# Picks of a token sorted by expert, their rows gathered beside the last eight experts, and the ternary weights moved into the second attention

### What is the reference?

```python
def _L0_ffn_ref(hidden_states, gate_weight, gate_up_proj, down_proj, similarity):
    probs = softmax(x @ gate_weight.T)
    top_val, top_idx = lax.top_k(probs, 8)          # 8 different experts of 64 for a token
    top_val = top_val / top_val.sum(-1)
    ...                                             # some picks may be rerouted
    xs = x[tok]                                     # rows sorted by expert
    gu = ragged_dot(xs, gate_up_proj, group_sizes)
    hact = silu(gate) * up
    y = ragged_dot(hact, down_proj, group_sizes)
    return zeros.at[tok].add(y * w[:, None])        # 8 weighted rows for a token

def _quantize(w):                                   # second layer
    gamma = mean(abs(w))
    return clip(round(w / (gamma + EPS)), -1.0, 1.0)
# second feed-forward part: silu(x @ Q(w1).T) * (x @ Q(w2).T) @ Q(w3).T
```

### What does the change do?

The eight picks of a token are sorted by their place in `ys_d`, and so by expert, on VectorE before the expert loop (`spos`, `gidx`); the weights are put in the same order by comparing places. Pick `j` of eight different experts of 64 can't be above expert 56 + j, so its rows can be gathered when that expert is stored. A batch's eight picks of both tiles now share the buffer, one slot for each pick, and a slot is filled for the next batch when `combine` has read it. The ternary matrices are loaded in the second attention, after the last `combine`, into the gather's buffer; their sums run at heads 1, 3, 6 and 7 of its batch 2 (the sum over partitions at head 11), and the rounding at heads 3, 5, 8 and 11 of its batch 3. The expert loop of SyncE is one loop in place of four. The order of norms, splits and first maxima between the two parts is rewritten.

```diff
+            ch.link(dve.tensor_scalar(npos, posi, -1.0, None, ALU.mult))
+            for t in range(TT):
+                ch.mark(dve.max(spos[:, t, :], npos[:, t, :]))
+            ch.settle()
+            ch.mark(dve.tensor_scalar(gidx, spos, -1.0, None, ALU.mult))
+            eight = [P, TT, TOPK, TOPK]
+            ch.link(dve.tensor_tensor(same, bc(spos.unsqueeze(3), eight), bc(npos.unsqueeze(2), eight), ALU.is_equal))
+            ch.link(dve.tensor_tensor(same, same, bc(exps.unsqueeze(2), eight), ALU.mult))
+            ch.link(dve.tensor_reduce(wts, same, AX.X, ALU.add))
...
-            for piece, (lo, hi) in enumerate(((1, 6), (6, 9), (9, 12), (12, E // RING))):
-                with sp.Fori(lo, hi) as i:
-                    for k in range(RING):
...
-                load_ternary(piece)
+            with sp.Fori(1, E // RING) as i:
+                for k in range(RING):
...
-            for r in range(RING):
-                pool.wait_ge(y_st[r], 16 * (E // RING))
...
-            def gather(results):
-                for t in range(TT):
-                    if t >= 2:
-                        pool.wait_ge(M["comb"], t - 1)
+            def gather(sorted_picks):
+                for b in range(B):
                     for j in range(TOPK):
...
+                        highest = E - TOPK + j
+                        if sorted_picks and b == 0:
+                            for n in range(highest - RING + 1 if j == 0 else highest, highest + 1):
+                                pool.wait_ge(y_st[n % RING], 16 * (n // RING + 1))
+                        if b:
+                            pool.wait_ge(M["comb"], TOPK * (b - 1) + j + 1)
+                        results = ys_d[0:(highest + 1) * CAP, :] if sorted_picks else ys_d
+                        for t in range(QT * b, QT * b + QT):
+                            pool.indirect_dma_start(yg[:, t % QT, j, :], None, results, bass.IndirectOffsetOnAxis(ap=gidx[:, t, j:j + 1], axis=0),
...
+                    if lay == 1 and b == 0:
+                        load_ternary()
...
+                            if lay == 1 and b == 2:
+                                if h in SUM_STEPS:
+                                    ternary_sum(SUM_STEPS[h])
+                                if h == SUM_HEAD[1]:
+                                    ternary_means()
+                            if lay == 1 and b == B - 1 and h in TERNARY_STEPS:
...
+                                ternary(TERNARY_STEPS[h])
...
-            for t in range(QT):
-                combine(t)
-            for b in range(LATE):
-                norms(b)
-                first_maxima(*FIRST_STOPS[b][0:2])
-                if b + 1 < LATE:
-                    combine(QT * (b + 1))
-                split1_rest(B + b)
-                split1_low(B + b)
-                first_maxima(*FIRST_STOPS[b][1:3])
-                if b + 1 < LATE:
-                    combine(QT * (b + 1) + 1)
+            combine(0)
+            norms(0)
+            combine(1, 0, 4)
+            split1_rest(B)
+            combine(1, 4, 5)
+            split1_low(B)
+            combine(1, 5, TOPK)
+            norms(1)
+            first_maxima(0, 3)
+            combine(2, 0, 3)
+            split1_rest(B + 1)
+            split1_low(B + 1)
+            first_maxima(3, 6)
+            combine(2, 3, TOPK)
+            norms(2)
+            first_maxima(6, 10)
+            split1_rest(B + 2)
+            split1_low(B + 2)
+            first_maxima(10, NH + LEAD)
```

More of the change, by code:

```diff
@@ L135, in program @@
         w3 = sb("w3", [P, FC, D])
-        w12_raw = view(arena, 16384, 2816).rearrange("p (w c n) -> p w c n", w=2, c=C)
-        below = view(arena, 10752, 2816).rearrange("p (w n) -> p w n", w=2)
+        w12_raw = view(arena, 20480, 2816).rearrange("p (w c n) -> p w c n", w=2, c=C)
+        below = view(arena, 28928, 1408)
         wsums = sb("wsums", [P, 4])
-        gamma = sb("gamma", [P, 3])
         thresh = sb("thresh", [P, 2, 3])
@@ L174, in program @@
         idx_kept = view(arena, 30592, 64).rearrange("p (t j) -> p t j", t=TT)
+        gidx = view(arena, 30656, 64).bitcast(I32).rearrange("p (t j) -> p t j", t=TT)
+        npos, spos = top, posf
+        same = fold[:, 512:1024].rearrange("p (t j i) -> p t j i", t=TT, j=TOPK)
         at[0] = 8192
@@ L249, in program @@
         ctx1_ld, s_st = ([sem(f"{n}{r}") for r in range(2)] for n in ("ctx1_ld", "s_st"))
-        W = {n: sem("w1_" + n) for n in ("ld", "sums", "sum_mm", "ready")}
+        W = {n: sem("w1_" + n) for n in ("ld", "sums", "ready")}
         F = {n: sem("f1_" + n) for n in ("xn", "xnT_mm", "hi", "r", "mid", "lo", "x_mm", "sg", "h", "out_mm", "x")}
@@ L256, in program @@
         w_ld, xs_ld, y_st = ([sem(f"{n}{r}") for r in range(RING)] for n in ("w_ld", "xs_ld", "y_st"))
-        g_ld = [[sem(f"g_ld{r}{half}") for half in range(2)] for r in range(2)]
+        g_ld = [sem(f"g_ld{j}") for j in range(TOPK)]
         O = {n: sem("o_" + n) for n in ("ld", "t_mm", "xsT", "gu_mm", "sg", "h", "y_mm", "y", "st")}
@@ L301, in program @@
         FIRST_HEADS = ((0, 0),) * 5 + ((0, 3), (3, NH + LEAD))
-        FIRST_STOPS = ((0, 0, 0), (0, 3, 5), (5, 9, NH + LEAD))
         LATE = B - 1
@@ L307, in program @@
         LATE_NORM = {8: 0, 9: 1, 10: 2, 11: 3, 12: 4, 13: 5, 14: 6, 15: 7}
+        SUM_HEAD = (2, 11)
+        SUM_STEPS = {1: 0, 3: 1, 6: 2, 7: 3}
+        TERNARY_STEPS = {3: 0, 5: 1, 8: 2, 11: 3}
         PARTS_HEAD = 4
@@ L325, in program @@
                     order += [(b - 1, ("pair", 1, u)) for u in units_of(lay)] + [(b - 1, "attT"), (b - 1, "out")]
+                if lay == 1 and b == 2:
+                    order += [(0, "sum")]
                 if b + 1 < B:
@@ L412, in store_split, with load_ternary @@
                         sp.dma_start(dst, q_parts[:, r, t]).then_inc(s_st[r], 16)
+            def load_ternary():
+                sp.wait_ge(M["comb"], TOPK * B)
+                for w in range(2):
+                    sp.dma_start(w12_raw[:, w], d[f"w{w + 1}"].rearrange("(c p) n -> p c n", p=P)).then_inc(W["ld"], 16)
+                full_rows = FF // P * P
+                sp.dma_start(w3[:, 0:FC - 1, :], d["w3"][0:full_rows].rearrange("(c p) n -> p c n", p=P)).then_inc(W["ld"], 16)
+                sp.dma_start(w3[0:FF - full_rows, FC - 1, :], d["w3"][full_rows:]).then_inc(W["ld"], 16)
             def feed_attention(lay):
@@ L491, in _ @@
             store_split(3)
[L492 to L498, removed]
-            sp.wait_ge(R["passes"], 1)
-            for piece, (lo, hi) in enumerate(((1, 6), (6, 9), (9, 12), (12, E // RING))):
-                with sp.Fori(lo, hi) as i:
-                    for k in range(RING):
[L504 to L508, removed]
-                load_ternary(piece)
+            sp.wait_ge(R["passes"], 1)
+            with sp.Fori(1, E // RING) as i:
+                for k in range(RING):
+                    n = i * RING + k
+                    sp.wait_ge(M["t_mm"], n - RING + 1)
+                    load_tokens(n, k)
+                    sp.wait_ge(M["y_mm"], n - RING + 1)
+                    load_weights(n, n, k)
             passes = sp.value_load(evi[0:1, OVER:OVER + 1], min_val=0, max_val=OVER)
@@ L628, in _, with all_stored @@
             pool.memset(V1.rearrange("p b s h w -> p (b s h) w")[:, :, HD:HD + 1], 1.0).then_inc(S["const"], 1)
-            for r in range(RING):
-                pool.wait_ge(y_st[r], 16 * (E // RING))
+            def all_stored():
+                for r in range(RING):
+                    pool.wait_ge(y_st[r], 16 * (E // RING))
             pool.wait_ge(R["passes"], 1)
             passes = pool.value_load(evi[0:1, OVER:OVER + 1], min_val=0, max_val=OVER)
-            def gather(results):
-                for t in range(TT):
-                    if t >= 2:
-                        pool.wait_ge(M["comb"], t - 1)
+            def gather(sorted_picks):
+                for b in range(B):
                     for j in range(TOPK):
-                        pool.indirect_dma_start(yg[:, t % 2, j, :], None, results, bass.IndirectOffsetOnAxis(ap=posi[:, t, j:j + 1], axis=0),
-                                                bounds_check=results.shape[0] - 1).then_inc(g_ld[t % 2][j // SELK], 16)
+                        highest = E - TOPK + j
[7 more added lines that the diff above has]
+                            pool.indirect_dma_start(yg[:, t % QT, j, :], None, results, bass.IndirectOffsetOnAxis(ap=gidx[:, t, j:j + 1], axis=0),
+                                                    bounds_check=results.shape[0] - 1).then_inc(g_ld[j], 16)
             with pool.If(passes > 0):
+                all_stored()
                 pool.wait_ge(R["scat"], 16 * PICKS)
@@ L650, in _ @@
                 pool.wait_ge(O["st"], 16 * (E + OVER))
-                gather(ys_d)
+                gather(False)
             with pool.Else():
-                gather(ys_d[0:E * CAP, :])
+                gather(True)
         @block.tensor
```

(103 more changed lines are left out.)

### What does the profiler show before the change?

One profiled execution on the slowest core, in us unless ns is written; L12 is line 12 of the kernel. 1 busy time (PEld: TensorE's weight loads), 2 busy tenths in 40 slices (PEclk: granted clock), 3 DMA queues, 4 the chain that ended last, 5 costly groups with the idle time before them and its releaser, 6 DMA issues.

```text
span 819.1 us, 11902 instructions
## 1 busy us (share of the span) xinstructions
PE 638.9 (78%) x3858; PEld 383.1 (47%) x3862; DVE 505.4 (62%) x1271; ACT 234.9 (29%) x356; POOL 170.1 (21%) x197
## 2 busy tenths in 40 slices
PE   3768579999986486999888899103558899998998
PEld 3344123443443244888677788102232344344555
DVE  5579887878775632455454455745869868653521
ACT  2233105555661033111010111001112455577210
POOL 3063200000077771000000000377770000000000
PEclk9889558999997599899999999656666899899999
DMA  7429395768322469688787878234550444400000
GB/s 201 140 92 179 99 229 130 189 137 261 105 91 103 167 221 267 191 258 254 239 260 222 264 230 241 62 100 129 139 142 16 60 78 60 59 2 1 1 26 26
DMA packets 100588, 116.15 MB, mean 142 GB/s; under 512 B 11480, under 2 KB 91452, under 8 KB 99004
## 3 DMA queue, kind: packets, MB, share of 16 engines
q1 hardware_dynamic: 81084, 86.18, 41.9%
q0 software_dynamic: 6144, 16.79, 6.8%
q10 hardware_dynamic: 13312, 12.59, 4.9%
HBM read 71.19 MB, written 44.04 MB: 141 GB/s over the span
## 4 chain that ended last, share of the span: by engine, by line
PE 44%; DVE 18%; DMA 16%; SPq 11%; issue 7%; POOL 2%; ACT 2%; POOLq 0%; DVEq 0%; ACTq 0%
DMA arena<-xs_d 9%; PE ps L973 6%; DVE r L1557 6%; PE ps L813 5%; SPq L393 5%; PE ps L778 5%; PE ps L794 4%; PE ps L979 4%; PE ps L1093 3%; PE ps L1105 3%; DMA arena<-parts_d 3%; PE ps L689 3%; POOL arena L639 2%; PE ps L966 2%; PE ps L841 2%
## 5 line engine op out<-in xcount | busy, mean ns | idle before, releaser
L1557 DVE TENSOR_REDUCE r<-ps 128x1 bf16<-128x257 f32 (+2 forms) x384 | 172.5, 509 | 38.7 <-PE ps L778 35.4
L1207 ACT ACTIVATE arena<-ps 128x1024 f32<-128x1024 f32 x128 | 131.0, 1024 | 130.6 <-PE ps L794 128.9
L778 PE MATMUL ps<-arena 96*128 96x512 bf16 (+1 forms) x256 | 106.6, 462 | 29.5 <-DVE r L1557 20.2
L639 POOL DMA_INDIRECT arena<-ys_d,posi x64 | 70.0, 1094 | 232.0 <-issue 230.5
L973 PE MATMUL ps<-arena 128*96 128x192 f32 x512 | 99.0, 339 | 0.1
L622 POOL DMA_INDIRECT xs_d<-xn,posi x64 | 64.5, 1008 | 148.9 <-issue 148.6
L813 PE MATMUL ps<-arena 128*17 128x256 f32 x1152 | 89.3, 397 | 4.8 <-ACT r L1216 4.7
L794 PE MATMUL ps<-arena 98*128 98x256 bf16 x512 | 84.1, 291 | 2.6 <-DMA arena<-r 2.6
L973 PEld LDWEIGHTS ps<-arena 128*96 128x96 f32 x512 | 81.7, 170 | 1.3 <-issue 0.4
L1293 ACT ACTIVATE arena<-ps 96x192 f32<-96x192 f32 x64 | 20.9, 326 | 169.1 <-PE ps L973 169.1
L979 PE MATMUL ps<-arena 96*96 96x256 f32 x256 | 67.5, 386 | 0.0
(11 more groups left out here) (207 smaller groups left out, 716.3 us busy)
## 6 DMA issues: line engine op xcount, KB each, us to landing
arena<-parts_d SPq DMA_DIRECT2D x96, 128.0 KB, 5.0
xs_d<-xnT SPq DMA_DIRECT2D x12, 1024.0 KB, 9.5
arena<-in_gu SPq DMA_DIRECT2D x64, 192.0 KB, 3.0
arena<-xs_d SPq DMA_DIRECT2D x64, 192.0 KB, 3.7
ys_d<-arena ACTq DMA_DIRECT2D x64, 192.0 KB, 3.8
arena<-parts_d SPq DMA_DIRECT2D x96, 64.0 KB, 5.5
arena<-in_dn SPq DMA_DIRECT2D x64, 96.0 KB, 3.4
parts_d<-arena SPq DMA_DIRECT2D x6, 768.0 KB, 3.7
```

The source lines that it names most:

```text
L639: pool.indirect_dma_start(yg[:, t % 2, j, :], None, results, bass.IndirectOffsetOnAxis(ap=posi[:, t, j:j + 1], axis=0), bounds_check=resul ...
L778: pe.matmul(ps[:, 4 + m % 2, :], Qst[b % 2][0:rows, h, t * P:(t + 1) * P], Kst[b % 2][0:rows, h, :], start=True, stop=True).then_inc(A["mx ...
L1207: act.activation(probs[:, n % 8].rearrange("p (a t) q -> p a (t q)", a=2), ps[:, 2 * (n % 2):2 * (n % 2) + 2, :], ACT.Exp, scale=SCALE).th ...
L1557: dve.tensor_reduce(negm[:, b % 2, t, seg, h:h + 1], ps[:, 4 + m % 2, lo:hi], AX.X, ALU.max, negate=True).then_inc(A["mx_red"], 1)
```

### How long did it take before?

| what | value |
|---|---|
| time, median of 3 runs (lowest to highest) | 818.19 us (817.24 to 818.6) |
| profiled execution, its time | 820.9 us |
| its span | 819.1 us |
| busy TensorE / VectorE / ScalarE / GpSimd | 638.9 / 505.4 / 234.9 / 170.1 us |
| shares of the chain that ended last | PE 44%, DVE 18%, DMA 16%, SyncE's queue 11% |
| gathers of expert rows on GpSimd | 64, busy 70.0 us |

### What happened to the run time?

The kernel now needs 4.9% less time.

The changed kernel took 786.51 us, the median of four executions (776.71 to 790.69), against 818.39 us (817.24 to 822.27) for the kernel before: the ratio is 0.9508, with a 95% interval of 0.9462 to 0.9555. Two of these four, at 789.57 and 790.69 us, are left out of the ratio because they lay over 1.5% above the fastest; the same kernel run again gave 781.59 us (779.87 to 783.73) and 0.956 (0.952 to 0.960), and this second measure is the one that the first experiments stand beside. The profiled execution took 783.44 us and its span is 781.7 us, 37.4 us less than the 819.1 us of before.

The account below looks back on a forecast made before the run. GpSimd's gathers were taken to bound the kernel between the expert loop and the second attention's main part. From 818 us, about 36 came off (20 gathers, 4.5 start, 12 loads) and 5 were added: 787 us, range 774 to 800.

Parts of the forecast that it names:

- Loads out of the loop: Expert loop: taking the ternary loads out of three rounds of four experts saves 12 us.
- Gathers beside the loop: Expert loop's end: 14 of batch 0's 16 gathers run beside the last eight experts, 20 us; GpSimd's start, 4.5 us.
- The path: Between expert loop and second attention's main part: TensorE and VectorE wait for GpSimd's 48 gathers, 1.41 us each.
- Contention of the gathers with the last stores and weights: Expert loop: gathers running beside it contend with the last stores and weights, costing 2 us.
- Sums and rounding in the attention: Second attention, batches 2 and 3: VectorE's moved work mostly fits in, but delays some maxima and residuals, costing 3 us.
- the forecast's worst case: Gathers stretch the last experts by 20 us, attention's loads take 12 back, moved VectorE work stalls TensorE 15: 829 us.

Follow-up runs that it names:

- the first experiments: Against the changed kernel: gathers waiting for all stores, 805.26 us; SyncE's expert loop cut into four, 783.2 us; that cut with ternary loads between, 802.68 us.

### Why was the prediction right in sum and missed in three terms?

Forecast were 787 us in a range of 774 to 800, 31 us less than before; the median was 786.51 us, and 781.59 when the kernel was run again. The two main causes are the ones that the forecast named. First, the ternary loads no longer stand in SyncE's queue ahead of the experts' tokens: with them put back alone the kernel took 802.68 us in place of 781.59. Second, the gathers of expert rows, which GpSimd issues at 1.31 us each and which the kernel waits for behind the expert loop, begin beside the last experts: with nothing but a wait for all 64 stores put back the kernel took 805.26 us. With loads, rounding and the gathers' start all put back it took 819.08 us, 0.9997 of the kernel before (0.9962 to 1.0032), so that nothing else of the change brings a measurable gain. The two single differences, 21.1 and 23.7 us, add up to more than the 37.5 us that all of it together costs; of the 23.7 us only 18.0 arise ahead of the 48th gather.

The terms, one by one:

- Loads out of the loop, forecast as 12 us. Too small: the three rounds with a load lost 5.0, 6.0 and 5.0 us to the 10.5 of the others, 16.0 us in all, and the last result copy came 17.6 us earlier. The forecast had one long round in its rows, 5.7 us, and took less for the two others. They cost as much. The late token load is only a part of it: with a load put back, TensorE stood idle for 3.7 us, and the expert after that ran at a clock of 0.50, 2.56 us for eight matmuls in place of 1.30. That an idle TensorE starts again at 1.2 GHz in place of 2.4 is what the Trainium skill says in "TensorE: Matmul & The Clock Gate", Part 1; the trace agrees, with 0.50 right after the idle stretch and 0.99 in the next expert. Whether the tokens come late for their place in the queue or because the DMA engines are full (their busy share was 1.05 in the idle stretch), no run separates.
- Gathers beside the loop, forecast as 14 of batch 0's 16 running beside the last eight experts and two following the last store, 20 us, and another 4.5 us for GpSimd's start. This step failed in its count. The first gather started at 488.21 us, 7.0 us after the result copy of expert 56 had started (481.17), since those rows have first to be stored (issued at 482.84, landed 4.4 us later), and only 10 us before the last copy ended. The last seven experts took 16.3 us from copy to copy, 14 gathers, priced at 1.41 us each, need 18.3 at the 1.31 that they took, so behind the first gather it was GpSimd's rate that set the pace, but for one gap of 0.68 us in place of 0.30. Eleven of sixteen started ahead of the last store's landing at 502.5 us and five behind it. As the wait for all stores put back shows, the early start is worth 18.0 us in place of 24.5, GpSimd's start included.
- The path, forecast as TensorE and VectorE waiting for all 48 gathers. In the changed kernel the chain of waits follows the gathers only to the 32nd (issued at 530.17 us); from 533.6 us on it runs through VectorE and TensorE, and VectorE's ten additions of batch 2 from 552.97 us on wait for no gather. The gain stands, as all gathers start earlier.
- A gain that was not forecast: between the last copy and the 48th gather the change gained 20.8 us (75.6 to 54.8), 2.8 more than the early start explains. The kernel before issued its first four gathers while VectorE rounded, and they were slow, by about 2.7 us; see the last section.
- Contention of the gathers with the last stores and weights, forecast as 2 us: no run shows any in the loop. The last three rounds of four experts took 10.50, 10.58 and 10.71 us after the change, and 10.55, 10.71 and 10.45 before.
- Sums and rounding in the attention, forecast as 3 us: about 2.3, an estimate from two stretches. From the copy of batch 3's maxima to the end, the five profiles with the rounding in the attention took 95.1 to 95.2 us, and the three with it in front 94.2. The sums of batch 2 raise VectorE's busy time there from 22.80 us to 27.78. The stretch seems as long as it was, 33.60 us before and 33.70 after, but the granted clock was 0.90 before and 0.95 after. At equal clock the stretch with the sums is longer by 1.3 to 1.5 us: 32.2 against 30.9 us at 1.00, 35.1 against 33.6 and 33.8 at 0.90.
- The ternary loads, which the forecast's worst case let take their 12 us again in the attention, cost nothing there that shows: the stretch of batch 1, in which they are issued, took 36.80 us before and after, at a granted clock of 0.96 both times.
- Moving the rounding is hardly a gain by itself: in the kernel before it ended ahead of the rows that the first addition waits for, and the 2.7 us of slow gathers that went with it are about what it costs in the attention. But the early gathers need it. With loads and rounding back in front and the gathers early, the kernel took 807.19 us, and the 48th gather ended 60.6 us behind the last copy in place of 54.2, since GpSimd waited 6.6 us for slots that VectorE could not free.

So the sum came out within 6 us by errors that partly cancel: the gain in the loop was forecast some 5 us too small, the gathers' early start some 6 too large, the costs some 3 too large, and 3 us of gain at the first gathers were not seen. That is in part luck, and so is the distance of 0.5 us from the first median, whose four executions lie between 776.71 and 790.69 us.

### What carries over to other kernels?

When a chain of equal operations on one engine bounds a stage, start it as early as its first input allows, and count how many fit before the old start from its own rate and from the moment at which that input has landed, not from the number of producers left. A bulk load beside a loop that waits for small loads can be paid twice, with the gap that it makes and with the lower clock after the gap; put it where nothing waits for the loads behind it, as in the second attention here. And whatever frees the buffer of such a chain must not stand behind other work on its engine.

### What did the runs show that was not expected?

GpSimd's gathers are slow beside VectorE's rounding. In the kernel before, the first four took 1.07, 1.27, 2.34 and 2.05 us while VectorE compared and rounded from 522.82 to 531.5 us; with the loads, the rounding and the late start put back they took 1.64, 1.58, 2.34 and 2.05, while with the rounding in the attention and the same late start they took 1.07, 1.01, 1.01 and 1.01. That is about 2.7 us of the path before (7.94 us from the first to the fifth gather, where four at 1.31 would be 5.24). While VectorE only summed (521.88 to 527.1 us in the kernel with the rounding in front), they kept to 1.01. The Trainium skill says in "SBUF — State Buffer", section "SBUF: two separate sides", that GpSimd cannot write the descriptors of its own DMAs while VectorE runs an operation in a 2-port performance mode. The traces agree in so far as gathers beside the rounding took up to 2.34 us in place of 1.01; which mode an operation ran in stands in no row, so the mechanism isn't shown here.

The main part of the second attention varied by more than the moved work costs: from the first to the last copy of the row maxima it took between 98.5 and 103.2 us over the profiles. Part of it goes with the clock, part with the sums. In the eight profiles batch 2's stretch took, with the sums in it, 32.2 us twice at a granted clock of 1.00, 33.7 and 35.3 at 0.95 and 35.1 at 0.90; without them it took 30.9 at 1.00, and 33.6 and 33.8 at 0.90. Four of these stretches, the first two with the sums (the changed kernel again, and with the late gathers) and the last two without (everything put back, and the kernel before):

```profile
654.59:686.82 32.23, 29.38 (x248) 13.26 (x247) 27.75 (x51) 18.39 (x21) 0.00 (x0) 1.00 0.26 39
672.86:707.96 35.10, 31.91 (x248) 14.07 (x247) 27.78 (x51) 18.39 (x21) 0.00 (x0) 0.90 0.25 35
...
691.28:722.22 30.94, 28.29 (x245) 12.96 (x244) 22.72 (x43) 18.41 (x21) 0.00 (x0) 1.00 0.30 40
691.30:724.90 33.60, 31.14 (x245) 13.83 (x244) 22.80 (x42) 18.39 (x21) 0.00 (x0) 0.90 0.27 37
```

Why one execution was granted more than another, the runs don't tell, nor why two kernels with the sums differ by 1.6 us at 0.95.
